# FFN of a transformer stack: output products in two alternating PSUM banks, low part of the normalised rows in two halves

## The edit

The FFN output products of batch b go to `pv[0]` for even b and to `po` for odd b, and `residual` reads the same bank. The first output product of a batch waits for the residual sum of two batches before (for batch 1: for the last residual sum of the cross-attention, which reads `po`; for batch 0 as before). `hTl` is written as two operations, one for each 128 rows of the contraction; the first hidden product of a batch after the first waits for the first half with a semaphore of its own, `ln_h0`, and for the second half ahead of its fourth matmul. The first product into `po` in the next layer waits for the last FFN residual sum.

```diff
-                    pe.wait_ge(b_xr, a.l * B)
+                    pe.wait_ge(c_xr, a.l * B)
...
-                residual(dve, c_f2, a.past, c_xr, B - 1, a.l * 24, pv[0])
+                residual(dve, c_f2, a.past, c_xr, B - 1, a.l * 24, c_bank(B - 1))
...
+        def c_bank(b):
+            return (pv[0], po)[b % 2]
...
-                mm_, i = (m - 3) % 8, (m - 3) % 4
+                mm_, i, bank = (m - 3) % 8, (m - 3) % 4, c_bank(a.b - (m < 3))
                 pe.wait_ge(c_gw, N(3))
-                if mm_ == 0 and mode != "first":
-                    pe.wait_ge(c_xr, a.t)
+                if mm_ == 0 and a.b > 1:
+                    pe.wait_ge(c_xr, a.t - 1)
+                elif mm_ == 0 and a.b:
+                    pe.wait_ge(b_xr, a.l * B + B)
                 elif mm_ == 0:
                     pe.wait_ge(b_ot, a.own * 2)
                 for q in range(2):
                     w = 2 * CH + mm_ * 256
-                    last = mm3(pe, pv[0][:, q * C:(q + 1) * C],
+                    last = mm3(pe, bank[:, q * C:(q + 1) * C],
...
             if new:
-                pe.wait_ge(ln_hT, a.lns + 1 + GIVEN)
+                if m == 0 and a.b:
+                    pe.wait_ge(ln_h0, a.l * B + a.b)
+                else:
+                    pe.wait_ge(ln_hT, a.lns + 1 + GIVEN)
...
                 for c in range(2):
                     w = m * 256 + c * P
+                    if m == 0 and c == 1:
+                        pe.wait_ge(ln_hT, a.lns + 1 + GIVEN)
...
-                residual(dve, c_f2, a.pairs, c_xr, b - 1, a.biases, pv[0])
+                residual(dve, c_f2, a.pairs, c_xr, b - 1, a.biases, c_bank(b - 1))
...
-                    ln_lo(dve, a.lns + 1)
+                    dve.wait_ge(ln_hh, a.lns + 2)
+                    for c in range(2):
+                        dve.tensor_tensor(hTl[:, c, :], htr[:, c, :], f(hTh[:, c, :]), ALU.subtract)\
+                            .then_inc((ln_h0, ln_hT)[c], 1)
```

More of the change, by code:

```diff
@@ L180, in build @@
         ln_hh = sem("ln_hh")
+        ln_h0 = sem("ln_h0")
         ln_hT = sem("ln_hT")
```

## The computation

```python
x = ca + x
h = _ln(x, ln3_g[i], ln3_b[i])
ff = jax.nn.gelu(h @ w_ff1[i] + b_ff1[i], approximate=False) @ w_ff2[i] + b_ff2[i]
x = ff + x
```

## The kernel as it stood

| What | Before |
|---|---|
| Time, median of 3 | 3187.15 us (3187.11 to 3190.31) |
| The profiled execution's own time | 3189.41 us |
| Its span | 3187.6 us |
| Busy: PE, PEld | 3066.3 us (96%), 2896.4 us (91%) |
| Busy: DVE, ACT, POOL | 2413.0 us, 2489.9 us, 2211.0 us (76%, 78%, 69%) |
| One FFN batch, 694.20 to 706.90: PE busy | 12.46 of 12.70 us |
| The same batch: DVE, ACT, POOL busy | 4.49, 8.04, 9.63 us |
| Starts of two matmuls in unbroken flow, FFN | 0.12 us apart |
| PEld (hidden products) waiting for `hTl`, whole span | 8.2 us, 28 times |
| PE (output products) waiting for `xres` from `pv`, whole span | 4.5 us, 28 times |

### Profiler output for the unedited kernel

One profiled execution on the slowest core, in us unless ns is written; L12 is line 12 of the kernel. 1 busy time (PEld: TensorE's weight loads), 2 busy tenths in 40 slices (PEclk: granted clock), 3 DMA queues, 4 the chain that ended last, 5 costly groups with the idle time before them and its releaser, 6 DMA issues.

```text
span 3187.6 us, 80333 instructions
## 1 busy us (share of the span) xinstructions
PE 3066.3 (96%) x25636; PEld 2896.4 (91%) x25636; DVE 2413.0 (76%) x5818; ACT 2489.9 (78%) x8185; POOL 2211.0 (69%) x2692
## 2 busy tenths in 40 slices
PE   7999999999999999999999999999999999999998
PEld 6888899998898899999888989999888899999886
DVE  6888888845888888864788878873778788883577
ACT  6787788967777888976778778886777878896655
POOL 6777767777777667777776766777776676778411
PEclk9999999999999999999999999999999999999999
DMA  2000011101000001101100001110100001111200
GB/s 100 21 7 13 7 25 37 32 24 39 21 13 7 13 17 38 32 24 33 34 7 13 7 17 30 39 24 27 40 14 7 13 14 27 32 37 41 68 14 14
DMA packets 94390, 81.15 MB, mean 25 GB/s; under 512 B 76720, under 2 KB 80816, under 8 KB 94128
## 3 DMA queue, kind: packets, MB, share of 16 engines
q1 hardware_dynamic: 92400, 76.23, 8.6%
q10 hardware_dynamic: 1728, 1.61, 0.2%
HBM read 55.26 MB, written 2.10 MB: 18 GB/s over the span
## 4 chain that ended last, share of the span: by engine, by line
PE 69%; ACT 11%; issue 8%; DVE 7%; POOL 4%; DMA 1%; ACTq 0%; POOLq 0%; SPq 0%; DVEq 0%
PE sc L571 7%; PE pj L264 6%; PE pt L554 5%; PE pj L265 5%; PE pj L266 4%; PE pv L264 3%; PE po L264 3%; PE pv L266 3%; PE pv L265 3%; PE pt L960 3%; PE po L265 3%; PE po L266 3%; PE pv L544 3%; PE sc L266 3%; PE sc L264 3%
## 5 line engine op out<-in xcount | busy, mean ns | idle before, releaser
L809 POOL TENSOR_TENSOR prob<-prob,rsum 128x512 f32<-128x512 f32 x512 | 536.0, 1047 | 377.2 <-DVE rsum L717 377.0
L651 ACT ACTIVATE prob<-sc,nmax 128x256 f32<-128x256 f32 x1024 | 478.1, 477 | 213.4 <-DVE nmax L712 213.2
L721 DVE TENSOR_TENSOR ptl<-pt,pth 128x512 fp32r<-128x512 f32 x512 | 352.4, 688 | 136.1 <-ACT pth L637 127.9
L798 POOL TENSOR_TENSOR otl<-otr,oth 128x256 fp32r<-128x256 f32 x512 | 378.8, 740 | 40.2
L712 DVE TENSOR_REDUCE nmax<-sc 128x2 f32<-128x512 f32 x512 | 350.9, 686 | 53.2 <-PE sc L571 46.0
L793 POOL TENSOR_TENSOR oth<-otr,ones 128x256 fp32r<-128x256 f32 x512 | 342.7, 669 | 56.3 <-DVE otr L731 48.5
L637 ACT ACTIVATE pth<-pt 128x512 fp32r<-128x512 f32 x512 | 306.9, 599 | 83.3 <-PE pt L554 75.5
L1044 ACT ACTIVATE prob<-sc,nmax 128x77 f32<-128x77 f32 x1024 | 319.1, 324 | 17.6 <-DVE nmax L1095 10.2
L544 PE MATMUL pv<-pth,vhl 128*128 128x256 f32 x1024 | 301.8, 317 | 21.3 <-DVE otr L731 14.1
L264 PE MATMUL pj<-hTh,w0h 128*128 128x256 f32 x1024 | 315.9, 309 | 6.1 <-DVE hTl L371 3.2
L554 PE MATMUL pt<-ident,prob 128*128 128x128 f32 x2048 | 311.1, 275 | 3.8 <-POOL prob L809 2.7
(11 more groups left out here) (300 smaller groups left out, 12165.2 us busy)
## 6 DMA issues: line engine op xcount, KB each, us to landing
staged<-in_wts SPq DMA_DIRECT2D x82, 512.0 KB, 3.6
kbk<-w0h SPq DMA_DIRECT2D x192, 39.0 KB, 2.0
kbk<-w0l SPq DMA_DIRECT2D x192, 39.0 KB, 2.0
landed<-in_wts SPq DMA_DIRECT2D x13, 512.0 KB, 5.9
kbk<-w1h SPq DMA_DIRECT2D x64, 39.0 KB, 2.0
kbk<-w1l SPq DMA_DIRECT2D x64, 39.0 KB, 2.0
out_y<-otr SPq DMA_DIRECT2D x8, 256.0 KB, 2.1
xres<-in_x SPq DMA_DIRECT2D x1, 1536.0 KB, 9.2
```

The source lines that it names most:

```text
L651: last = act.activation(prob[:, j, q * S:(q + 1) * S], sc[j][:, q * S:(q + 1) * S], ACT.Exp, bias=nmax[:, j, q:q + 1], accum_out=psums[:, ...
L721: dve.tensor_tensor(ptl[:, j, :], pt[j][:, :], f(pth[:, j, :]), ALU.subtract).then_inc(a_pl, 1)
L798: pool.tensor_tensor(otl[:, m, :], otr[:, m, :], f(oth[:, m, :]), ALU.subtract)\
L809: pool.tensor_tensor(v, v, rsum[:, j, 0:2].unsqueeze(2).to_broadcast([P, 2, S]), ALU.mult).then_inc(a_nm, 1)
```

## Timing with the edit

The edit cost 0.52% of the run time.

The changed kernel takes 3204.75 us (median of 6, 3203.65 to 3206.0) against 3187.6 us before (median of 6): a ratio of 1.0052, 95% interval 1.0039 to 1.0065. It is 17.2 us slower; the forecast was 18 us faster.

The account below looks back on a forecast made before the run. TensorE was taken to bound the FFN stage; 0.34 + 0.39 - 0.08 = 0.65 us per transition, 28 times, takes 18.2 us off 3187.15, giving 3169 us, range 3164 to 3178.

Parts of the forecast that it names:

- What bounds the FFN, and where: FFN stage: TensorE sets the pace, matmuls 0.12 us apart, and stops at two places once per batch transition.
- The alternating banks: First output product of a batch: with the other bank the residual sum runs beside TensorE, saving 0.32 us, with restart 0.39.
- The give-back at the transposes: Transposes: TensorE arrives 0.39 us sooner, but the normalised rows end only at 689.54, so some 0.08 us is lost again.
- The halves: `hTl` at a batch's first hidden product: two operations of about 0.42 us each, both ready before TensorE needs them.
- That 0.34: Saving per transition at a batch's first hidden product: 0.24 us of wait plus some 0.10 us for restarting after a stop.
- GpSimd has idle time in every batch and follows TensorE: FFN batches: ScalarE and GpSimd were both said to have idle time and follow TensorE; no time was put on it.
- The way to a slower time: A 0.76 us half comes 0.40 us too late and transposes take the residual gain: 3198 us; chance of slower 0.03.
- The number of places: Batch transitions: the waits occur 28 times, seven per layer, each saving 0.65 us.
- What the two waits could give: Waits at the first hidden product and the residual sum: 18.2 us off 3187.15 over 28 transitions.

## Afterwards

### Why the prediction was wrong

The main cause is the second half of the normalised rows' low part (`hTl`), which VectorE now writes as an operation of its own. In all 31 places where the changed kernel writes the two halves, GpSimd began an operation with two SBUF operands between them. The second half, 0.41 us of work, then stood for 1.49 to 1.50 us until GpSimd was through. With GpSimd's operation moved one slot later and nothing else altered, the two halves took 0.83 us in place of 1.91, and the kernel 3177.6 us in place of 3204.75: 27 us less, more than the whole loss of 17 us. The halves alone, without the banks, took 3214.73 us; the banks alone 3180.0 us; the kernel before, run beside them, 3188.15 us.

- **What bounds the FFN, and where.** Said: TensorE sets the pace and stops at two places per batch, for `hTl` and for the residual sum. Right: with the causes of both out of the way a batch went from 12.67 to 12.05 us.
- **The alternating banks: 0.39 us off, 0.08 given back at the transposes.** Right: the first output product starts 0.12 us after the matmul in front of it, and the banks alone saved 0.37 us a batch. The give-back at the transposes was sized wrongly both ways. In layer 0 it came in one interval of six, with 0.1 us (12.38 us against 12.28, banks alone); in the last batch of the first three layers it took the whole gain, as told below.
- **The halves: 0.42 us each, the second ready before TensorE is through with the first, so no wait.** This is the step that failed. It scaled the duration of one operation, as if nothing else could come between the two. The first half fits (0.48 us). The second took 1.50 us, and TensorE stood 0.80 us in the middle of a first hidden product, 28 times. The halves alone cost 0.80 us a batch where 0.34 was to be saved. That 0.34 was too large as well: undisturbed, the halves save 0.24 us (0.61 with both parts less 0.37 for the banks). The prediction put 0.10 us down to the stop, because the second matmul of a batch started 0.22 us after the first and not 0.12; without the stop it still starts 0.19 us after it.
- **GpSimd has idle time in every batch and follows TensorE.** True, and beside the point: what mattered was not how busy it is but that it starts an operation within the 0.76 us of `hTl`. The trace of before showed it: GpSimd's operation on a weight chunk began 0.17 us after `hTl` and was recorded as 1.74 us, where its least was 1.29. That extra 0.45 us is a wait behind VectorE, harmless there: with GpSimd's operation moved on the kernel before it took 1.29 us, and the kernel 3188.57 us against 3188.15. It was the sign that the two exclude each other, and cutting VectorE's operation in two handed GpSimd the turn.
- **The way to a slower time.** The prediction had it in form (a second half that comes too late for three matmuls to cover), with a half as dear as the whole, 0.76 us, and without a mechanism; it gave it a chance of 0.03. It was twice as dear.
- **The number of places.** Said: 28, seven in each layer, each with the whole gain. The halves met GpSimd in three more: at the change of layer the last batch writes its `hTl` for the next layer in halves too, with another weight operation of GpSimd beside it, and TensorE waited 1.31 us there. In the other direction the last batch of the first three layers gains nothing: in layer 0, from the seventh `hTl` to the next layer's, it took 13.11 us before, 13.10 with the banks alone and 13.08 with both parts undisturbed. TensorE came sooner to the transposes of that batch and waited for the normalised rows there, 0.85 us in place of 0.23.
- **What the two waits could give.** With both parts undisturbed, the six intervals of each layer were shorter by 15.4 us in all four layers together, and the stretch behind the seventh `hTl` of the last layer by 0.6: 16.1 us. The three changes of layer, still disturbed, cost 3.4 us (from that `hTl` to the next layer's first VectorE operation on its product, 4.45 us in place of 3.30 each), which leaves 12.6. That execution was 11.0 us shorter than the profiled one of the kernel before; between its first two `hTl` operations, ahead of any FFN, it lost 1.9 us, and no run takes that apart. The medians differ by 10.6 us. The forecast of 18 us would have been too much even undisturbed.
- **The sum of the loss.** In layer 0: six batches of +0.42, the last batch +0.79 (13.90 against 13.11), the start of the next layer +1.13 (4.43 against 3.30), together +4.4 us. Three such layers are 13.3 us; in the last layer the six batches cost 2.4 and the stretch behind the seventh `hTl` 0.4. Together that is 16.1 us; 15.9 lie between the two profiled executions, 17.2 between the medians.

The Trainium skill, SBUF — State Buffer, section "SBUF: two separate sides", says that the port pair which VectorE and GpSimd share is "an exclusive lock, not a bandwidth split", taken for a whole instruction by whichever starts first, and that a VectorE operation with two SBUF inputs takes part in it against a GpSimd operation that reads SBUF. The traces here agree. The second half ended 0.29 us behind GpSimd's operation, and GpSimd's own operation was 0.17 us longer than alone, no more than the 0.32 us of the first half that were still to run when it was recorded as begun. That fits a late start and needs no slowing over its length. That it is this pair of ports and not something else the two engines share is the Trainium skill's word; the runs show the exclusion and its price.

### What to carry to other kernels

Before an operation is cut in two so that its reader can start sooner, look at what the other engines have queued at that moment: here a waiting GpSimd operation got its turn between the pieces in all 31 places, and the piece behind it paid for all of it (1.50 us in place of 0.41). A GpSimd operation that is recorded longer beside one VectorE operation than elsewhere (1.74 against 1.29 us here) may already be waiting for it; harmless as that was, it told who would wait after the cut. Here the remedy was order: moving GpSimd's operation behind the critical one cost nothing (3188.57 against 3188.15 us on the kernel before) and turned the same change from 17 us slower to 10.6 us faster.

### What was not expected of the hardware

VectorE's normalisation of the rows (`norm`, two operations, one SBUF tensor each beside per-row scalars) varies in a like way: 1.13 to 1.15 us in some FFN batches of layer 0 and 1.50 to 1.64 us in others of the same kernels. Beside those of 1.55 us and more, two or three of GpSimd's low parts run in a row (1.54 us from 688.79 in the changed kernel); in the short ones they are apart. The statistics, which also read one SBUF tensor, took 0.74 us for two with a GpSimd operation beside them that took its usual 0.74 us (684.00 and 684.16, both parts with GpSimd's weight operation moved). That `norm` waits for GpSimd is argued from this overlap; no run took it apart.
